# Every second piece of the result is stored through POOL's queue

## The edit

Pieces 0, 2, 4, 6 and 8 are still issued by SP. Pieces 1, 3, 5 and 7 are issued by POOL, after its work in the loop, and they raise a semaphore of their own. Each of the two queues waits at the end for its own stores.

```diff
-        finished, ffn_in_psum, stored = sem("finished"), sem("ffn_in_psum"), sem("stored")
+        finished, ffn_in_psum = sem("finished"), sem("ffn_in_psum")
+        stored, stored_by_pool = sem("stored"), sem("stored_by_pool")
...
             for n, (lo, hi) in enumerate(PIECES):
-                sp.wait_ge(finished, n + 1)
-                sp.dma_start(out[lo:hi].rearrange("b s d -> s b d"), out_sb[:, lo:hi, :]).then_inc(stored, 16)
-            sp.wait_ge(stored, 16 * len(PIECES))
+                if n % 2 == 0:
+                    sp.wait_ge(finished, n + 1)
+                    sp.dma_start(out[lo:hi].rearrange("b s d -> s b d"), out_sb[:, lo:hi, :]).then_inc(stored, 16)
+            sp.wait_ge(stored, 16 * len(PIECES[::2]))
...
+            for n, (lo, hi) in enumerate(PIECES):
+                if n % 2 == 1:
+                    pool.wait_ge(finished, n + 1)
+                    nc.gpsimd.dma_start(out[lo:hi].rearrange("b s d -> s b d"), out_sb[:, lo:hi, :]).then_inc(stored_by_pool, 16)
+            pool.wait_ge(stored_by_pool, 16 * len(PIECES[1::2]))
```

## The computation

```python
x = x + xattn(layernorm(x), ctx, Wq, bq, Wk, bk, Wv, bv)
x = x + ffn(layernorm(x), weight, gamma, beta)

# xattn
q, k, v = input_seq @ Wq.T + bq, ctx @ Wk.T + bk, ctx @ Wv.T + bv
attended = softmax(q @ k.T) @ v
# ffn
xn = (x - mu) * rsqrt(var + 1e-5) * gamma + beta
scale = maximum(max(abs(xn)), 1e-8) / 127        # one maximum over the whole tensor
xq = round(clip(xn / scale, -127, 127)) * scale
wq = alpha * sign(w) * (abs(w) > 0.7 * mean(abs(w)))
return xq @ wq.T
```

## Baseline

| | |
|---|---|
| median of 3 runs | 102.83 us (102.44 to 104.04) |
| profiled execution | 103.91 us, span 101.8 us |
| PE busy | 92.3 us (91%) |
| DVE busy | 71.7 us (70%) |
| ACT busy | 55.5 us (55%) |
| POOL busy | 28.2 us (28%) |
| HBM read, written | 15.29 MB, 1.84 MB |
| stores, issue to landing | 7 of 224 KB: 2.9 us; 2 of 112 KB: 2.0 us |

### Its profile

How to read it: one execution, slowest core, us unless ns; L and a number is a source line. 1 busy time by engine, 2 the same in 40 slices (tenths; PEclk the granted TensorE clock), 3 DMA queues, 4 the chain that set the end, 5 groups by cost and what they waited for, 6 DMA issues and landing times.

```text
span 101.8 us, 1975 instructions
## 1 busy us (share of the span) xinstructions
PE 92.3 (91%) x630; PEld 79.9 (78%) x630; DVE 71.7 (70%) x232; ACT 55.5 (55%) x135; POOL 28.2 (28%) x52
## 2 busy tenths in 40 slices
PE   5999799999979999999999999999999997768920
PEld 5997589798759788699789798979879896746910
DVE  0445676387288999983889798439879677879950
ACT  5033445465617772954795558277736855529700
POOL 3220222234042827047031707400431422200000
PEclk9999999999999999999999999999999999999997
DMA  2999999999999999857228658460500000001894
GB/s 58 228 284 248 265 285 264 259 282 236 257 253 240 257 259 266 238 188 207 94 45 264 169 146 267 111 212 10 151 0 0 0 0 3 0 6 35 252 291 144
DMA packets 9593, 17.24 MB, mean 169 GB/s; under 512 B 1072, under 2 KB 5280, under 8 KB 9584
## 3 DMA queue, kind: packets, MB, share of 16 engines
q1 hardware_dynamic: 9584, 17.13, 63.4%
HBM read 15.29 MB, written 1.84 MB: 168 GB/s over the span
## 4 chain that ended last, share of the span: by engine, by line
PE 55%; DMA 15%; SPq 10%; DVE 10%; issue 4%; ACT 2%; DVEq 0%
DMA x_sb<-x 15%; PE ps_o L371 14%; PE ps_sc L346 11%; PE ps_att L389 8%; PE ps_pt L356 4%; PE ps_q L334 2%; PE ps_z L420 2%; PE ps_xn L334 2%; DVE xn L668 2%; SPq L191 2%; SPq L186 2%; SPq L195 2%; SPq L196 2%; DVE x_sb L719 1%; PE ps_sc L516 1%
## 5 line engine op out<-in xcount | busy, mean ns | idle before, releaser
L371 PE MATMUL ps_o<-probs_t,ctx_sb 125*128 125x112 f32 x186 | 23.2, 274 | 0.0
L346 PE MATMUL ps_sc<-ctx_t_sb,q_t 128*112 128x375 f32 x64 | 23.0, 481 | 0.0
L371 PEld LDWEIGHTS ps_o<-probs_t,ctx_sb 125*128 125x128 f32 x186 | 22.3, 192 | 0.0
L261 POOL TENSOR_TENSOR rstd<-ve,minus_half 112x1 f32<-112x1 f32 x16 | 8.8, 549 | 46.1 <-DVE ve L734 46.1
L550 ACT ACTIVATE probs<-ps_sc,neg_max 112x375 f32<-112x375 f32 x16 | 9.1, 571 | 10.3 <-DVE neg_max L690 10.2
L346 PEld LDWEIGHTS ps_sc<-ctx_t_sb,q_t 128*112 128x112 f32 x64 | 10.1, 177 | 4.6 <-ACT q_t L543 0.4
L572 ACT ACTIVATE z<-x_sb,shift,rstd 112x256 f32<-112x256 f32 x15 | 9.1, 609 | 6.5 <-DVE shift L741 6.5
L255 POOL TENSOR_TENSOR x_sb<-x_sb,bv_all 112x256 f32<-112x256 f32 x16 | 11.6, 732 | 1.9 <-DMA bv_all<-bv 1.9
L652 DVE BATCH_NORM_STATS2 stats<-x_sb 112x6 f32<-112x256 f32 x16 | 6.5, 414 | 7.5 <-DMA x_sb<-x 7.5
L690 DVE TENSOR_REDUCE neg_max<-ps_sc 112x1 f32<-112x375 f32 x16 | 8.7, 541 | 3.7 <-PE ps_sc L346 3.6
L389 PE MATMUL ps_att<-wv_hi,o_hi 128*112 128x256 f32 x30 | 9.6, 403 | 0.3 <-DVE x_sb L719 0.3
(11 more groups left out here) (149 smaller groups left out, 164.9 us busy)
## 6 DMA issues: line engine op xcount, KB each, us to landing
ctx_t_sb<-ctx_t SPq DMA_DIRECT2D x16, 375.0 KB, 6.7
ctx_sb<-ctx SPq DMA_DIRECT2D x16, 336.0 KB
out<-x_sb SPq DMA_DIRECT2D x7, 224.0 KB, 2.9
x_sb<-x SPq DMA_DIRECT2D x2, 448.0 KB, 13.3
x_sb<-x SPq DMA_DIRECT2D x3, 224.0 KB, 7.6
ctx_sb<-ctx SPq DMA_DIRECT2D x16, 39.0 KB
wf_sb<-wvf SPq DMA_DIRECT2D x1, 258.0 KB, 11.7
wqk_sb<-wqk SPq DMA_DIRECT2D x1, 256.0 KB, 3.2
```

What stands on the lines that cost most here:

```text
L261: nc.gpsimd.tensor_tensor(rstd2[:, b:b + 1], ve2[:, b:b + 1], minus_half[:, 0:1], ALU.pow).then_inc(rstd2_ready, 1)
L346: last = nc.tensor.matmul(ps_sc[b % 2][0:SQ, 0:SK], q_t[:, g % 2, k, q_cols(b)], ctx_t_sb[:, b % RT, k * SK:(k + 1) * SK], start=(k == 0), ...
L371: last = nc.tensor.matmul(to, ctx_sb[:, b % RC, j * D + m * P:j * D + (m + 1) * P], probs_t[:, b % 2, j * SQ:(j + 1) * SQ], start=(j == 0) ...
```

## Expected

The prediction took the tail to be bound by transfer engines moving 1.84 MB at 286 to 296 GB/s. 0 removed plus 0 to 1.2 us added, taken as +0.6, gave 103.4 us, range 102.4 to 105.2.

## On the chip

The kernel now needs 3.3% more time.

The changed kernel took 106.59 us in the median (105.69 to 107.89, 4 runs) against 103.06 us before (102.44 to 104.04, 4 runs): a ratio of 1.033 with a 95% interval of 1.019 to 1.048. The interval lies above 1, so the kernel is slower, but it leaves open whether by more than 2%. Timed a second time it took 105.65 us (104.38 to 107.11) against 103.93, a ratio of 1.013 (0.999 to 1.027), which by itself does not exclude that nothing changed. The two intervals share 1.019 to 1.027. Every ratio here leaves out the runs of a kernel that took over 1.5% longer than its fastest one, while the medians count all runs, so the two can differ a little.

The account below looks back on a forecast made before the run.

Parts of the forecast that it names:

- SP's queue is no bottleneck: In the tail: one issue holds SP's queue about 0.33 us, DVE delivers every 0.66 to 0.87 us; 0 removed.
- POOL has 0.9 to 2.2 us to spare for its last issue: At piece 7: finished at 97.31 us, landing at 99.2 to 100.5 against the present last landing at about 101.4.
- The strongest way to the other side: POOL's queue: 2 us or more per issue against 1.33 between pieces, span 1.8 us more; dearer still, 105.3 us.
- the engines stay full: In the tail: with about 1 us per POOL issue, bytes arrive in time and SP's last piece ends as before.
- 0 to 1.2 us added, I take +0.6: At the end: POOL's later start shifts bytes there and two queues must be awaited; 0 to 1.2 us, taken +0.6.
- POOL's later first byte moves bytes toward the end: In the store tail: part of the 0 to 1.2 us added; a 224 KB piece is 0.78 us at 292 GB/s.

## Review

### Why the prediction was wrong

The main cause of the slowdown: stores that POOL issues leave the 16 transfer engines less full, and the stage in which the results are stored is limited by exactly those engines. With four of nine pieces on POOL they moved 234 to 272 GB/s in the middle of the stage, where SP alone gave 266 to 312, and the stage from the first store's issue to the end took 10.53 us and 10.51 us in two traces against 8.85. With three of the pieces on ACT's queue instead, the stage took 9.11 us and the time was unchanged (ratio 0.998); with the same three on POOL's queue the stage took 10.17. With all nine on POOL's queue the time rose by 3.5% (ratio 1.035, 1.019 to 1.052).

- *The stage ends in moving 1.84 MB, SP's queue is no bottleneck, so halving its issues removes nothing.* Right. With SP and ACT sharing the stores, which takes issues from SP as well, the ratio was 0.998 (0.991 to 1.006). The Trainium skill (DMA: Bandwidth & Descriptors, Issuing engines are not separate DMA queues) says that issuing from several engines saves only the sequencer's time to start the transfers; the run with ACT's queue agrees. With POOL's queue the measurement differs from it: there the stage got 1.68 us longer.
- *POOL has 0.9 to 2.2 us to spare for its last issue, and about 1 us per issue would do.* Right for the issue: about 0.3 us from DVE's end to its start and 0.66 to 0.71 us for itself, together about 1 us. The strongest way to the other side, issues of 2 us or more piling up, did not happen. (The 105.3 us named for it do not come out of its terms: its 1.8 us on 102.8 make 104.6.) But the spare time was reckoned with a landing after at most 3.2 us, and POOL's last store needed 4.7.
- *Then the bytes are all there in time, the engines stay full, and the last piece ends as before.* This step failed. The share of time in which the engines were busy fell to 0.82 to 0.94 in the middle of the stage, from 0.92 to 0.99, and it was 0.82 and 0.89 even after all stores had been issued. In the median a 224 KB store needed 4.1 to 4.2 us to land from either queue instead of 2.9. I took the rate of SP's queue for that of the engines, whatever feeds them. SP's last piece paid for it: it landed 4.2 us after its issue instead of 2.9. That makes 1.30 of the stage's 1.68 us; the other 0.38 lie behind the last landing, and no run says what they are.
- *0 to 1.2 us added, I take +0.6.* Mis-sized because of that step. The stage adds 1.68 us, and the time outside the span gives back 0.29 (105.97 - 104.19 = 1.78 against 103.91 - 101.84 = 2.07), so 1.4 us net. Of the two timings of the changed kernel, the second's 1.3% is 1.3 us; the first's 3.3% is more than the stage explains.
- *POOL's later first byte moves bytes toward the end.* The hole exists (99 GB/s against 209 in the second us of the stage), but with piece 1 alone on POOL it was made up, and the stage took 8.73 us. With piece 1 back on SP and three later pieces on POOL, 1.32 of the 1.68 us stayed. The Trainium skill (DMA: Bandwidth & Descriptors, Latency and other measured facts) puts a first byte at about 1 us from GpSimd against 0.6 from SP; the landings of a 112 KB store, 2.5 us against 1.9, differ by 0.6, which is near. The start of the stage was not where most of the time went.

What stays open: why POOL's stores fill the engines less. Each of them starts later, and their packets are larger (2.8 KB against 1 KB), but no run changed the packet size or the start alone. Also open is what makes up the rest of the first timing's 3.5 us. The first store was issued at 92.99 us before, and at 93.66 and 92.81 in two traces of the changed kernel, so the work ahead of the stores scatters by more than half a us, and these traces show no constant loss in it.

### What to carry to other kernels

Before moving transfers to another issuer, ask whether issuing or moving is the limit: here the issuing queue had 0.33 us of work per 0.66 us, the engines were 92 to 99% busy, so a second issuer had nothing to remove. In this kernel, which ends in stores that fill the transfer engines, SP's queue was best, ACT's on three of the nine pieces did as well, and POOL's cost time; that is the order in which to try them in one like it. And split a difference at the first store's issue: the changed kernel's stage repeated to 0.02 us in two traces (10.53 and 10.51), and that with SP alone to 0.08 (8.85 and 8.93), while the first four executions of the changed kernel spread over 2.2 us.

### What the runs showed of the hardware that was not expected

- With all nine stores on POOL the engines' rate climbed through the stage, 106, 169, 223, 205, 275, 254, 305 GB/s in successive us, although POOL issued one store every 0.66 us from the start, the first two of 112 KB and the others of 224. SP's queue was at 209 and 266 GB/s in its second and third us.
- With only a 112 KB store on POOL, SP's later stores ran at 292 to 336 GB/s, in good part faster than the 266 to 312 of the kernel with SP alone, and so the hole at the start was made up. This is one trace, and why it ran faster is open.
- A 112 KB load from POOL's queue at the start of the kernel went with a landing of 5.0 us instead of 2.3 for a weight load of SP, and PE waited 2.5 us for it; the time rose to 108.8 us against 104.75. The load also stood earlier in the program, so which of the two did it is open.
- The time outside the span went with the use of POOL's queue: 2.0 to 2.3 us with none, 1.8 to 1.9 with POOL's stores up to the end, 2.2 to 2.7 with POOL's queue used for piece 1 alone, 2.4 to 2.5 with it used for the early load alone.
